# A first part in two phases, q and k loaded by chunks, and three new order tables, in a kernel of attention and experts on one core

**Profiler page.** How to read it: one execution, slowest core, us unless ns; L and a number is a source line. 1 busy time by engine, 2 the same in 40 slices (tenths; PEclk the granted TensorE clock), 3 DMA queues, 4 the chain that set the end, 5 groups by cost and what they waited for, 6 DMA issues and landing times.

```text
span 2136.5 us, 44411 instructions
## 1 busy us (share of the span) xinstructions
PE 2053.6 (96%) x17512; PEld 1259.4 (59%) x17512; DVE 1642.9 (77%) x3058; ACT 1537.4 (72%) x3258; POOL 738.2 (35%) x710
## 2 busy tenths in 40 slices
PE   6948999999999999999999999999999999999997
PEld 3534566566655666566656655566656665677454
DVE  5456888778877788778878787778877887765997
ACT  3403778767877877878887787787788788774764
POOL 3057333132321422143312323043214232244676
PEclk9965999999999999999999999999999999999999
DMA  5895400022220321123111222032112321110444
GB/s 176 275 141 42 67 31 18 9 45 42 42 62 18 63 38 42 36 50 59 42 36 40 47 42 66 19 53 48 41 37 45 58 47 45 50 56 25 127 139 133
DMA packets 108721, 130.92 MB, mean 61 GB/s; under 512 B 41106, under 2 KB 84628, under 8 KB 106980
## 3 DMA queue, kind: packets, MB, share of 16 engines
q1 hardware_dynamic: 99428, 108.90, 22.9%
q0 software_dynamic: 9088, 19.22, 3.7%
HBM read 83.97 MB, written 43.59 MB: 60 GB/s over the span
## 4 chain that ended last, share of the span: by engine, by line
PE 89%; DVE 4%; DMA 3%; POOL 1%; ACT 1%; issue 1%; SPq 1%; DVEq 0%; ACTq 0%; POOLq 0%
PE bank L1030 24%; PE bank L979 14%; PE bank L1000 14%; PE bank L1097 14%; PE bank L1083 12%; PE bank L892 4%; PE bank L912 3%; DVE part L1254 2%; DMA q_op<-rows 1%; PE bank L919 1%; DMA k_op<-qk_d 1%; PE bank L1059 1%; PE bank L1006 1%; PE bank L982 1%; DVE keep L1243 0%
## 5 line engine op out<-in xcount | busy, mean ns | idle before, releaser
L1254 DVE TENSOR_REDUCE part<-bank 128x1 f32<-128x512 f32 (+3 forms) x2304 | 1360.9, 640 | 371.4 <-PE bank L979 286.2
L833 ACT ACTIVATE zone<-bank 128x512 f32<-128x512 f32 (+3 forms) x2304 | 1158.0, 573 | 461.0 <-PE bank L1000 295.8
L979 PE MATMUL bank<-k_op,q_op 48*128 48x512 f32 (+3 forms) x2304 | 834.7, 497 | 17.6 <-DMA k_op<-qk_d 16.8
L1000 PE MATMUL bank<-q_op,k_op 50*128 50x512 f32 (+3 forms) x2304 | 827.0, 474 | 19.8 <-DMA q_op<-rows 13.5
L1030 PE MATMUL bank<-zone,v_op 128*17 128x512 f32 (+3 forms) x4608 | 568.3, 568 | 1.1 <-ACT zone L833 0.8
L1000 PEld LDWEIGHTS bank<-q_op,k_op 50*128 50x128 f32 x2304 | 356.0, 188 | 199.6 <-issue 86.6
L979 PEld LDWEIGHTS bank<-k_op,q_op 48*128 48x128 f32 x2304 | 356.2, 190 | 184.3 <-issue 107.0
L727 POOL TENSOR_TENSOR tanh<-tanh,zone 128x512 f32<-128x512 f32 x160 | 204.8, 1280 | 634.1 <-ACT tanh L854 633.0
L1083 PE MATMUL bank<-slab_xt,w_sb 64*128 64x256 f32 x2560 | 398.2, 384 | 0.4 <-DVE part L1254 0.4
L1097 PE MATMUL bank<-w_sb,zone 64*128 64x256 f32 x2560 | 393.0, 386 | 1.4 <-POOL zone L729 1.4
L1097 PEld LDWEIGHTS bank<-w_sb,zone 64*128 64x128 f32 x2560 | 276.3, 188 | 80.1 <-issue 40.7
(11 more groups left out here) (127 smaller groups left out, 1269.4 us busy)
## 6 DMA issues: line engine op xcount, KB each, us to landing
qk_d<-zone SPq DMA_DIRECT2D x16, 1024.0 KB, 5.4
q_op<-qk_d SPq DMA_DIRECT2D x48, 256.0 KB, 5.8
k_op<-qk_d SPq DMA_DIRECT2D x48, 256.0 KB, 7.1
y_d<-y_sb SPq DMA_DIRECT2D x40, 256.0 KB, 2.0
w_sb<-in_w SPq DMA_DIRECT2D x32, 256.0 KB
w_sb<-in_w SPq DMA_DIRECT2D x8, 1024.0 KB
zone<-in_x SPq DMA_DIRECT2D x8, 512.0 KB, 8.3
xn_d<-zone SPq DMA_DIRECT2D x8, 512.0 KB, 8.8
```

What stands on the lines that cost most here:

```text
L833: s.activation(prob[:, k % P_SLOTS, off:], bank[plan.bank[x]][:, 0:CH - off], ACT.Exp).then_inc(s_done, 1)
L979: last = t.matmul(o[:, 0:w], q_[own, i * P:(i + 1) * P], km[own, j * CH:j * CH + w], start=True, stop=True)
L1000: last = t.matmul(o[:, 0:CH - off], k_[own, b * P:(b + 1) * P], q[own, c * CH + off:(c + 1) * CH], start=True, stop=True)
L1254: v.tensor_reduce(part[:, h, i, j:j + 1], bank[plan.bank[x]][:, 0:w], AX.X, ALU.max).then_inc(m_free, 1)
```

**Starting point.**

- time, median of 3 runs: 2135.44 us (2135.38 to 2136.87)
- the profiled execution: 2138.2 us, span 2136.5 us
- mean granted clock of the tensor engine: 0.974
- PE, tensor engine, busy: 2053.6 us, 96%
- DVE, vector engine, busy: 1642.9 us, 77%
- ACT, scalar engine, busy: 1537.4 us, 72%
- POOL, busy: 738.2 us, 35%
- chain that ended last: PE 89%, DVE 4%, DMA 3%

**Computes.**

```python
xn = layernorm(x)                                  # (1, 4096, 256)
q, k, v = split(xn @ in_proj_weight.T)             # 16 heads of 16
attention = softmax(q @ k.T / sqrt(16) + causal mask)
attn = (attention @ v) @ out_proj_weight.T

scores = softmax(xn @ wg)                          # 8 experts
gates, idx = top_k(scores, 2)                      # gates are normalised to sum 1
pos = slot of each (token, choice)                 # by running counts, at most C = 1280 slots for each expert
y = silu(disp @ fc1_w.T + fc1_b) @ fc2_w + fc2_b   # hidden size 1024
res = xn + sum(gates * y[pos])
out = x + attn + layernorm(res) * gamma + beta
```

**Modification.** The first part becomes two phases: all chunks are normalised and transposed into buffers that later hold weights, with the logits in matmuls of their own, while only chunks 0 and 1 are projected; the other six chunks follow, with the routing among them. q and k of a chunk are loaded by SP after the store two chunks later, and M waits for each chunk's own load. The loads of the first weights come behind the rows of chunk 1, and the ones of the second k operand stand on POOL between the two halves of the scatter. All three order tables are replaced.

```diff
 FIRST_ORDER = (
-    "M0M1M2M3M4M5M6M0M1M2M3M4R5M6M0M1M2M3M4M5M6M0M1M2M3M4S5S6S0R1M2M3S5S6M4M0M1M5M2M6S3M4M0M1VS3M5M2S6M3S4M6VM0S1S5"
+    "M0M1M2M3M4M5M6M0M1R2M3M4M5M6M0M1M2M3M4M5M6M0M1M2S3M4M5S6M0M1S3R2M4S6M3M5M0M6M1S2S4M3M5S2M0M4S2VM6M1M2M3M5M0S4"
...
 ORDER = (
-    "S1S2S6M5M4S3M0F1S5M2M6VM4S3S0M2F61M5S4S3FM0S2M4FM5M3M0S4VFS2S5FM4S3FM0S2FS5M4FM3GM0GVS2M5M4M3VM0S6S5M4S3S1O2M0"
+    "M6S5S0S3S2M4M1F5M6S0S3M4M2M1VS6S4M5F20S3M6FS1S4M5M6VM3FS5M1S4FM6FM3S5M1S4FS6FFGM3GM5M4M1VVS6M3S5M2S4S1O0M3S6"
...
+QK_BANKS, LOGITS_BANK = (2, 3, 4), 5
...
+        xt = [flat[c // 2][:, c % 2 * DC * CH:(c % 2 + 1) * DC * CH].rearrange("p (d t) -> p d t", d=DC) for c in range(NC)]
...
+            def load_first(c):
+                sp.wait_ge(split_store[c % 2], 32 * (c // 2 + 1))
+                for g in range(3):
+                    for op, parts, first in ((q_op, Q_PARTS, 0), (k_op, K_PARTS, D)):
+                        for h in range(2):
+                            a, row = HALF * h + g * DH, first + h * DH
+                            sp.dma_start(op[0][a:a + DH, c * CH:(c + 1) * CH].bitcast(F32),
+                                         qk_d[parts[g], row:row + DH, c * CH:(c + 1) * CH]).then_inc(qk_first[c], 16)
...
+            for c in range(2, NC):
+                store_qk(c)
+                load_first(c - 2)
+            for c in range(NC - 2, NC):
+                load_first(c)
...
-            for i in range(2):
-                sp.wait_ge(split_store[i], 32 * (NC // 2 + 1))
-            sp.wait_ge(ones_done, 2)
-            for load in loads(0, 0):
-                load()
-            for i in range(2):
-                sp.wait_ge(xn_store[i], 16 * (NC // 2 + 1))
-            sp.wait_ge(rounds_ready, 2)
-            sp.wait_ge(pos_ready, 1)
...
+                    if x == ("R", 1, 0) and r == 0:
+                        sp.wait_ge(v_done, NT)
+                        for load in loads(0, 0):
+                            load()
+                    elif x == ("R", 3, 0) and r == 0:
+                        sp.wait_ge(rounds_ready, 2)
...
+            scatter_tokens(0)
+            wait(v_free, 2 + NT)
+            v_operand(0, 0)
...
+            ones(1, rounds_ready)
+            scatter_tokens(1)
...
+            def pe_logits(c):
                 pe.wait_ge(xt_ready, c + 1)
                 for j in range(TPC):
+                    a = (c * TPC + j) * E
                     for d in range(DC):
+                        last = t.matmul(bank[LOGITS_BANK][:, a:a + E], xt[c][:, d, j * P:(j + 1) * P], wq_sb[:, d, 3 * D:],
+                                        start=d == 0, stop=d == DC - 1, skip_group_check=True)
+                last.then_inc(logits_done, 1)
...
-                        last = t.matmul(bank[6 + j % 2][:, 0:D + E], xt[par][:, d, j * P:(j + 1) * P],
-                                        wq_sb[:, d, 2 * D:], start=d == 0, stop=d == DC - 1)
+                        last = t.matmul(bank[6 + j % 2][:, 0:D], xt[c][:, d, j * P:(j + 1) * P],
+                                        wq_sb[:, d, 2 * D:3 * D], start=d == 0, stop=d == DC - 1)
...
+            pe_turn(0)
+            pe_turn(1)
+            pe_logits(0)
+            pe_logits(1)
+            pe_qkv(0)
+            for c in range(2, 5):
+                pe_turn(c)
+                if c > 2:
+                    pe_logits(c - 1)
+            pe_logits(4)
+            pe_qkv(1)
+            for c in range(5, NC):
+                pe_turn(c)
+                if c > 5:
+                    pe_logits(c - 1)
+            pe_logits(NC - 1)
+            pe_qkv(2)
+            pe_qkv(3)
+            for k in range(TOPK):
+                pe_count(k)
+            for c in range(4, NC):
+                pe_qkv(c)
...
-                if r == 0:
-                    pe.wait_ge(qk_load[0], 192)
...
+                        if r == 0 and not later and i // TPC > loaded:
+                            loaded = i // TPC
+                            pe.wait_ge(qk_first[loaded], 192)
```

More of the change, by code:

```diff
@@ L113 @@
+    "S2S4S6B51VS0S3S2S4VTS6S1C50S3S2VS4US6S1S3VS0S5S2S4B61VS3TS0S5VS2S4S1S6S3TC05VS2S4S1S6VS3US2O4S1S0VS5S6S3S2VS1"
+    "S0S4S5UVS6TS3US2S1VS0S4S5S6VS3S2S1S0VVB45O6C32B10C45C62"
 )
@@ L339, in build @@
         r_hotb = view(1280, 256, BF16).rearrange("p (k i e) -> p k i e", k=TOPK, e=E)
-        r_own = view(3072, 512).rearrange("p (k i e) -> p k i e", k=TOPK, e=E)
-        r_small = [view(3584 + i * 64, 64).rearrange("p (k i) -> p k i", k=TOPK) for i in range(6)]
-        r_one = [view(3968 + i * 32, 32) for i in range(4)]
+        r_own = view(0, 512).rearrange("p (k i e) -> p k i e", k=TOPK, e=E)
+        r_small = [view(1536 + i * 64, 64).rearrange("p (k i) -> p k i", k=TOPK) for i in range(6)]
+        r_one = [view(1920 + i * 32, 32) for i in range(4)]
         bao = [rows_g[:, 3, 0], rows_g[:, 3, 1], rows_g[:, 6, 0], rows_g[:, 6, 1], rows_g[:, 7, 0], rows_g[:, 7, 1]] + [
@@ L360, in build @@
         stat_done, rstd_done, xn_done = sem("stat_done"), sem("rstd_done"), sem("xn_done")
-        xn_store = [sem(f"xn_store{i}") for i in range(2)]
+        xn_store = [sem(f"xn_store{i}") for i in range(4)]
+        logits_done, logits_ready = sem("logits_done"), sem("logits_ready")
+        qk_first = [sem(f"qk_first{c}") for c in range(NC)]
         turned, xt_ready, qk_done, high_done, low_done = (
@@ L365, in build @@
         v_done, v_free = sem("v_done"), sem("v_free")
-        rt_dve, rt_act, rt_hot, rt_pe, pos_ready = (sem(n) for n in ("rt_dve", "rt_act", "rt_hot", "rt_pe", "pos_ready"))
+        rt_dve, rt_act, rt_hot, rt_pe, rt_gate, pos_ready = (
+            sem(n) for n in ("rt_dve", "rt_act", "rt_hot", "rt_pe", "rt_gate", "pos_ready"))
         zero_dma, scatter, slot_load = sem("zero_dma"), sem("scatter"), sem("slot_load")
@@ L401, in beta_step @@
             return (k, phase) if 0 < r < ROUNDS - 1 and k < NT // 2 else (k, None)
[L404 to L413, removed]
         block = ctx.enter_context(nc.Block())
@@ L419, in _, with load_x @@
         def _(sp):
[L420 to L425, removed]
+            def load_x(c):
+                if c >= 2:
+                    sp.wait_ge(xn_done, c - 1)
+                sp.dma_start(x_in[c % 2], x_t[:, c * TPC:(c + 1) * TPC, :]).then_inc(x_dma[c % 2], 16)
+            load_x(0)
+            load_x(1)
             sp.dma_start(wq_sb[:, :, 0:3 * D], wqkv.rearrange("(c p) f -> p c f", p=P)).then_inc(const_dma, 16)
@@ L431, in _, with store_xn, store_qk @@
             sp.dma_start(y_d[E * CAP:, :].rearrange("a (b d) -> (a b) d", b=2), zeros[0:2, :]).then_inc(zero_dma, 16)
-            def store_front(c, par):
+            def store_xn(c):
                 sp.wait_ge(xn_done, c + 1)
-                sp.dma_start(xn_t[:, bass.ds(c * TPC, TPC), :], xn[par]).then_inc(xn_store[par], 16)
-                sp.wait_ge(low_done, 4 * c + 8)
-                for s in range(2):
[L439 to L448, removed]
+                sp.dma_start(xn_t[:, c * TPC:(c + 1) * TPC, :], xn[c % 4]).then_inc(xn_store[c % 4], 16)
+                if c + 2 < NC:
+                    load_x(c + 2)
+            def store_qk(c):
+                sp.wait_ge(low_done, 4 * c + 4)
+                for s in range(2):
+                    sp.dma_start(qk_d[s].rearrange("(w p) t -> p w t", p=P)[:, :, c * CH:(c + 1) * CH],
+                                 split[c % 2][:, s]).then_inc(split_store[c % 2], 16)
+            def load_first(c):
[6 more added lines that the diff above has]
+                                         qk_d[parts[g], row:row + DH, c * CH:(c + 1) * CH]).then_inc(qk_first[c], 16)
+            for c in range(4):
+                store_xn(c)
+            store_qk(0)
+            for c in range(4, NC):
+                store_xn(c)
+            store_qk(1)
+            sp.wait_ge(ones_done, 2)
+            for c in range(2, NC):
[3 more added lines that the diff above has]
+                load_first(c)
             def loads(r, par):
@@ L456, in loads @@
                 out = []
-                for g in range(3):
+                for g in range(3 if r else 0):
                     for op, parts, first in ((q_op, Q_PARTS, 0), (k_op, K_PARTS, D)):
@@ L558, in sp_round @@
                             load_x_beta(1)
-                    if x[0] in "RO":
+                    if x == ("R", 1, 0) and r == 0:
[4 more added lines that the diff above has]
+                        sp.wait_ge(rounds_ready, 2)
+                        opened = True
+                    elif x[0] in "RO" and opened:
                         for load in due[:LOADS]:
@@ L648, in ones @@
                     wait(done, h + 1)
-            chunks(pool, begin_chunk, pool_chunk, between=ones_rows)
+            deviation(0)
+            deviation(1)
+            deviation(2)
+            wait(rstd_done, 6)
+            ones(0, ones_done)
+            for c in range(3, NC):
+                deviation(c)
             def v_operand(r, par):
```

(219 more changed lines are left out.)

152 lines of the change are left out of this document (68 added, 84 removed).

**Estimate beforehand.** The tensor engine was taken to set the end: about 65 us lost to idle time and low clock, less 12.6 us for logits and some 7 us for waits, left 45 us gained. Predicted 2088 us, range 2062 to 2108.

**Effect.** The kernel now needs 1.6% more time.

The change made the kernel slower: 2171.52 us in the median of 4 runs (2166.66 to 2173.68) against 2135.41 us, a ratio of 1.0165 with a 95% interval of 1.0146 to 1.0184. The profiled execution took 2166.66 us, its span 2164.8 us.

The account below looks back on a forecast made before the run.

Parts of the forecast that it names:

- 65 us: Tensor engine, mostly 100 to 200 us: 38 us idle plus 19 and 8 us lost to low clock.
- The routing beside the projections: First part: the routing's counts move between projections, where vector engine and DMA work beside them; no cost was named.
- M begins when the last projection is done: End of projections: M starts on chunk 0 at once, removing the wait on storing and loading all q and k.
- The loads by chunks at nothing: Before M: q and k of chunk 0 count as loaded long before; no cost was given for their loads.
- The clock stays high: Tensor engine, never out of work for long, expected to keep its clock; low clock had lost 19 us plus 8.
- 12.6 us for the logits: First part: 64 separate logits matmuls, each with its own 197 ns weight load, add 12.6 us on a busy engine.
- 7 us for x and the start: First phase's waits on x, and a start where M outruns the vector engine: some 7 us taken off, an estimate.
- The tables at nothing: Rounds: new order tables cost nothing, as the tensor engine binds before and after; overlap may shift some us either way.
- The strongest way to the other side: New tables fit worse: 3% on 1,830 us behind 300 us costs 55 us, time 2145 us; any slowdown over 0.2%: 0.04.

**Why the prediction missed.**

The prediction was 2088 us, 47 us faster; the time was 2171.5 us, 36 us slower. It had said that the tensor engine loses 65 us behind the projections, of which the change would give back 45 (by that sum 2090 us, not 2088). The loss is there in the kernel before, in its idle time and its low clock. What the change would do with it was wrong: the first exponential comes 26 us later, in a span that is 28 us longer.

- **The routing beside the projections: this step failed.** The prediction let the routing move between projections, where it would cost only its counts. The counts did cost just 7 us. But behind them comes the scatter of the tokens, 64 indirect writes by POOL. It began at 113 us and not at 134, and so ran beside the stores of q and k, which before were done. These stores ran mostly at 80 to 230 GB/s, where they run at 370 to 390 without the scatter; one took 27 us, and the tensor engine waited on the buffer in which q and k are split. **This is the main cause of the slower time:** with one eighth of the scatter, and all else as changed, the kernel took 2142.6 us, 29 us less. Held back behind the projections, the scatter left the stores at 5.5 us in the median, but then the first slab (block of tokens) of the expert came 19 us late, and the time was 2184.1 us.
- **M begins when the last projection is done: right, but that projection came later than priced.** M waited for no load of q and k. Before, the last projection ended at 111.7 us, and the first maximum of M came 34 us later. With one eighth of the scatter the gap was 1.5 us, but the last projection ended at 150.9 us. The prediction had put 20 us ahead of it, and it was 39: 23 for the logits, 7 for the counts, and, by difference, 9 for waits on x and the rest. So M began no earlier than before even then (152.4 us against 146.1), and with the full scatter at 166.0.
- **The loads by chunks at nothing: wrong.** They are 96 small transfers, and SP needs mostly 0.46 us for each. The last 36 stood ahead of the rows that the first S needs, so the first exponential came 28 us after the first M (22 us before). With those loads put behind the first rows, this gap was 9 us, yet the time was 2181.0 us: the next rows stood behind the loads and 2 MB of weights, with the scatter still running, and landed 17 us after their issue. With the same order, one eighth of the scatter and two more edits they landed after 3.8 us. The prediction took q and k as loaded long before, and gave the queue that issues the loads no cost.
- **The clock stays high: wrong, as a consequence.** The tensor engine was idle for 9 us between 140 and 160 us and for 13 us between 180 and 200 us, and the granted clock was 0.77, 0.67 and 0.50 in the three windows from 140 us on.
- **12.6 us for the logits: mis-sized by two.** The prediction counted 64 matmuls and one weight load for each. The profile shows 128 of either, as it does for the projections of the kernel before, and 23 us of weight loads, some of them at a granted clock of 0.66 (40 to 60 us).
- **7 us for x and the start: about the right size, and without effect on the time.** With the normalisation ahead of the next chunk's statistics, the projections of chunks 1 and 2 began 8.6 and 4.0 us earlier. The time did not move (2171.5 us), since the stores ended last.
- **The tables at nothing: right in the sum by luck, wrong in the parts.** All rounds together took 2 us more: the six middle rounds 14.1 us more, the first and the last 12 us less. In the new middle table O of one chunk stands just ahead of R of another, SP issues two loads of 256 KB between them, and the rows land 3 us late once a round; a stretch at the low clock follows. With the pair exchanged, a middle round took 230.6 us (235.5 with the change, 233.3 before), and the time was 2155.8 us. The strongest way to the other side, tables that fit the chip worse by 3%, came as 1% of the middle rounds, and from the order on a queue.

With one eighth of the scatter, the pair exchanged, x normalised earlier and the last loads behind the first rows, the kernel took 2092.9 us, a ratio of 0.980 (0.977 to 0.983). That this is close to 2088 us is luck. The prediction had 45 us from the first 300 us and nothing from the tables; of the 46 us by which this kernel's profiled execution is shorter than the one before, 17 come up to the first exponential, 4 in the first round and 25 in the later rounds. That kernel leaves out most of the scatter, so it is no better version. Whether the full scatter can be placed so that it hurts neither the stores nor the first slab was not tried.

**What to carry to other kernels.**

When work moves earlier, list all that it triggers, on every engine, and ask which transfers will be under way then: here the routing was cheap, and the scatter behind it was not. Cost a queue by the number of its transfers as well as by their bytes, and look at what small, urgent transfer stands behind them. When a total comes out near the forecast, compare it part by part before the account is called right. In a table of steps, the order on the engine that issues DMA counts as much as the order on the one that computes.

**What the runs showed of the hardware.**

- A stream of 4-byte indirect writes, one instruction of 128 of them every 1.28 us, took the stores beside it from 370 to 390 GB/s to mostly 80 to 230. The queue of these writes has itself 2.8% of the 16 engines' time from 100 to 160 us. Why so little slows the rest so much, no run here shows.
- The Trainium skill, in DMA: Bandwidth & Descriptors, section "Issuing engines are not separate DMA queues", says that transfers run on the same 16 engines and interleave, whichever engine started them. The trace agrees: POOL's scatter slowed SP's stores, 5.5 us to 19.3 us in the median.
- The same section of the Trainium skill calls the time to initiate a DMA usually small relative to the DMA itself. That holds here for one load by chunks alone, and not for a row of them: with the scatter held back a load landed in 2.0 to 2.2 us in the median, but SP issued them mostly 0.46 us apart, one after the other, and the last 36 with the store ahead of them took it 20 us in the kernel after.
- The loss beside the scatter varies: with the same code in the first part, one store took 27 us in one profiled execution and 37 us in another, and the first exponential came at 194.0 and at 206.6 us.
